# Keys and values of the second attention drawn during the first maxima of the first, and key stacking ordered by part

## The chip, the cores and the metric

The kernel runs on all 8 cores of one Trainium2 chip, one batch element on each. The metric is the device time of the slowest core, in microseconds.

## What is computed

A decoder of four blocks on 100 tokens of width 128, each block an attention to 1,444 context rows and a feed-forward stage. The change touches the first attention and the preparation of the second. Per core, in short:

```python
# x: (100, 128) tokens; ctx: (1444, 128); H = 16 heads of width HD = 8
def attend0(x, ctx):                     # block 0
    q, k, v = split(x_norm @ Wq0.T + bq0), split(ctx @ Wk0.T + bk0), split(ctx @ Wv0.T + bv0)
    p = softmax(where(mask == 0, OFF, q @ k.T))      # mask (100, 1444)
    return x + tanh(g_xattn[0]) * (join(p @ v) @ Wo0.T + bo0)
# block 0 feed-forward, then block 1: its keys and values of the context depend on ctx alone
k1 = split(ctx @ Wka1 + bka1)            # "keys1"
v1 = split(ctx @ Wva1 + bva1)            # "values1"
# block 1 attends to the context and to the tokens themselves; blocks 2 and 3 follow
```

## The kernel before

Heads come in four groups of four. For each group TensorE draws the scores twice: once with queries on partitions, in two halves of 722 keys, from which VectorE takes the row maxima, and once with keys on partitions, where the negated maxima enter as additional rows of the queries and ScalarE takes the exponentials. Keys and queries are split into three bf16 parts; the key parts are placed six times on the partitions ("stacked") by DMA, six issues for each half of the early head pairs, and a half's maxima wait for all six. A ring of three two-bank slots of PSUM (banks 0 to 5) passes work from TensorE to ScalarE or VectorE; banks 6 and 7 accumulate the weighted values. The list of steps orders TensorE's work: the maxima of group 0, their row, and then exponentials of one group between the maxima of the next. Keys and values of the second attention are steps of that list too, between the exponentials of groups 1 and 2. "Keepers" are matmuls whose results nobody reads, placed where TensorE would be idle.

Of the kernel before, what the change touches and what calls it, by code (L numbers as in the profile page):

```python
# [32 lines left out]
BANK = 512  # L33
# [150 lines left out]
KEEPERS = {(0, "max", 0, 0, 0): 6, (0, "row", 0): 11, (0, "exp", 0, 0): 2, (0, "max", 2, 0, 0): 3, (0, "exp", 1, 2): 1,  # L184
# [47 lines left out]
def flamingo(nc, A, out):  # L232
    ctx = ExitStack()
    with ctx:
# [170 lines left out]
        def bank(i, parts, cols):  # L405
            return psum[0:parts, i, 0:cols]
# [4 lines left out]
        ring = Ring(sem, "a", (0, 2, 4))  # L411
# [3 lines left out]
        def _(pe):  # L415
# [33 lines left out]
            def keys(layer, half, by):  # L449
                s = ring.fill(pe, ("keys%d" % layer, half), by)  # L450
                for i in range(2):
                    k0 = (2 * half + i) * KQ
                    m = mm(bank(s + i, D, KQ), W["ka1"] if layer else keys0_weights[:, :], ctxT[:, k0:k0 + KQ])
                m.then_inc(ring.full, 1)

            def values(layer, half):
                if (layer, half) == (0, 0):

                    pe.wait_ge(sem("accumulators_set"), 1)
                    s, full = 6, sem("first_values_drawn")  # L460
                else:
                    s, full = ring.fill(pe, ("values%d" % layer, half), "act"), ring.full
                for k, c in enumerate(range(8) if half == 0 else range(8, NCH)):
                    m = mm(bank(s + k // 4, ROWS[c], BANK)[:, k % 4 * D:k % 4 * D + D],
                           ctxT[:, c * CK:c * CK + ROWS[c]], W["va1" if layer else "v0"])
                m.then_inc(full, 1)

# [20 lines left out]
            def attention(layer):  # L488
# [3 lines left out]
                for step in STEPS[layer]:  # L492
                    kind = step[0]
                    use = (layer,) + step
                    if kind == "max":
                        _, g, i, half = step
                        s = ring.fill(pe, use, "dve")
                        keep_clock(KEEPERS.get(use, 2 if (layer, g) == (0, 0) else 0), s)
# [26 lines left out]
                    elif kind == "row":  # L525

                        s = ring.fill(pe, use, "dve")
                        keep_clock(KEEPERS.get(use, 0), s)
                        pe.wait_ge(sem("max_ready"), GROUPS * layer + step[1] + 1)
                        mm(psum[STACK:128, s, 0:T], mx[:, :], ident[0:T, 0:T]).then_inc(ring.full, 1)  # L530
                    elif kind == "exp":
                        _, g, cp = step
                        s = ring.fill(pe, use, "act")
                        keep_clock(KEEPERS.get(use, 0), s)
                        if cp == 0:
                            pe.wait_ge(sem("shift_placed"), GROUPS * layer + g + 1)
                            if g == 0:
                                pe.wait_ge(sem("shift_ones_placed"), 5 if layer else 1)
                                if layer == 0:
                                    pe.wait_ge(sem("mask_rows_placed"), 1)  # L540
                                    pe.wait_ge(sem("identb_loaded"), 16)
# [8 lines left out]
                    elif kind == "weigh":  # L550
                        source, g = step[1], step[2]
                        d = drawn + probs.index(step[1:])
                        if g == 0 and source == "exp" and step[3] == 0:

                            if layer == 0:
                                pe.wait_ge(sem("first_values_copied"), 1)
                            ring.after_emptied(pe, ("values%d" % layer, 1))
# [39 lines left out]
                    elif kind == "norm":  # L597
                        if step[1:] == (0, 0):
                            pe.wait_ge(sem("norms_loaded"), 16)
                            ring.after_emptied(pe, ("context", 1))  # L600
                        norm(*step[1:])
                    elif kind == "keys1":
                        if step[1] == 0:
                            pe.wait_ge(sem("context1_loaded"), 16)
                        keys(1, step[1], "act")
                    elif kind == "values1":
                        values(1, step[1])
                    elif kind == "slot_weights" and step[1] == 0:
                        pe.wait_ge(sem("layer2_loaded"), 16)
                        s = ring.fill(pe, step, "act")  # L610
                        pe.transpose(bank(s, D, D), W["f1wv"], ident)
                        for k, row in enumerate((W["lnlg"], W["lnlb"])):
                            mm(bank(s + 1, D, D + 2)[:, D + k:D + k + 1], row[0:1, :], ones[0:1, 0:1])
                        mm(bank(s + 1, 1, D), W["f1bv"], W["f1wo"]).then_inc(ring.full, 1)
                    elif kind == "slot_weights":
                        ring.after_emptied(pe, ("slot_weights", 0))
                        s = ring.fill(pe, step, "act")
                        mm(bank(s, D, D), slot_weights[:, :], W["f1wo"]).then_inc(ring.full, 1)
                    elif kind == "slots_turned":
                        pe.wait_ge(sem("layer1_loaded"), 16)  # L620
                        pe.wait_ge(sem("slots_scaled"), 1)
                        s = ring.fill(pe, step, "dve")
                        pe.transpose(bank(s, D, NSLOT), slots_scaled[:, :], ident[0:NSLOT, 0:NSLOT])
                        mm(bank(s + 1, D, 1), slots_scaled[:, :], ones[0:NSLOT, 0:1]).then_inc(ring.full, 1)
                    elif kind == "slots_bias":
                        ring.after_emptied(pe, ("slots_turned",))
                        s = ring.fill(pe, step, "dve")
                        mm(bank(s, NSLOT, 1), W["f1w1b"], small[:, 8:9])
                        for k in range(3):
                            m = mm(bank(s + 1, D, 3 * NSLOT)[:, k * NSLOT:(k + 1) * NSLOT],  # L630
                                   W["f1whh"][:, k * D:(k + 1) * D], slotsT)
                        m.then_inc(ring.full, 1)
                    elif kind == "ternary":
                        pe.wait_ge(sem("ternary_sums"), 1)
                        s = ring.fill(pe, step, "dve")
                        mm(bank(s, 128, 2), ones[:, :], tern[:, 0:2]).then_inc(ring.full, 1)
# [37 lines left out]
            for half in range(2):  # L674
                pe.wait_ge(sem("context_loaded_%d" % half), 16)
                keys(0, half, "dve")
            stack_queries(0)
            pe.wait_ge(sem("first_loaded"), 16)
            for half in range(2):
                values(0, half)  # L680
# [361 lines left out]
        def _(act):  # L1042
# [11 lines left out]
            def copy_values(layer, half):  # L1054
                if (layer, half) == (0, 0):
                    act.wait_ge(sem("first_values_drawn"), 1)
                    s = 6
                else:
                    s = ring.take(act, ("values%d" % layer, half), "act")
                def by_head(parts, i, n):  # L1060
                    return bank(s + i, parts, n * D).rearrange("p (c h d) -> p c h d", c=n, h=H)
                if half == 0:
                    i = act.copy(Vo[0:CK, layer, 0:8, :, 0:HD],
                                 slot(s, CK, BANK).rearrange("p a (c h d) -> p (a c) h d", h=H, d=HD))
                    if layer:
                        taken(i)
                    else:
                        i.then_inc(sem("first_values_copied"), 1)
                else:
                    act.copy(Vo[0:CK, layer, 8:NCH - 1, :, 0:HD], by_head(CK, 0, 3))  # L1070
                    taken(act.copy(Vo[0:LAST, layer, NCH - 1, :, 0:HD],
                                   bank(s, LAST, BANK)[:, 3 * D:4 * D].rearrange("p (h d) -> p h d", h=H)))
# [22 lines left out]
            def attention(layer):  # L1095
                probs = [step for step in STEPS[layer] if step[0] in ("exp", "own_exp")]
                drawn = layer * 24
                for step in STEPS[layer]:
# [33 lines left out]
                    elif kind == "keys1":  # L1132
                        half = step[1]
                        s = ring.take(act, step, "act")
                        k0, k1 = half * 2 * KQ, (half + 1) * 2 * KQ
                        pair = "p (a k) -> p a k"
                        if half == 0:

                            for h in range(2):
                                act.wait_ge(sem("early_keys_stacked_%d" % h), 16 * 6)  # L1140
                            act.wait_ge(sem("late_keys_stacked"), 16 * 6)
                            act.wait_ge(sem("mask_rows_placed"), 1)
                        act.activation(keys1[:, k0:k1].rearrange(pair, a=2), slot(s, D, KQ), ACT.Identity,
                                       bias=W["bka1"][:, 0:1])
                        i = act.activation(kparts[:, 0, k0:k1].rearrange(pair, a=2), slot(s, D, KQ), ACT.Identity,
                                           bias=W["bka1"][:, 0:1])
                        taken(i)
# [13 lines left out]
                    elif kind == "values1":  # L1161
                        half = step[1]
                        copy_values(1, half)
# [14 lines left out]
            copy_tokens(0)  # L1178
            act.dma_start(mask_rows_in, A["mask_rows"]).then_inc(sem("mask_rows_loaded"), 16)
            act.wait_ge(sem("identb_loaded"), 16)  # L1180
            act.wait_ge(sem("select_cleared"), 1)
            for r, part in enumerate(QUERY_PART):
                i = act.copy(select[:, part, :, r:STACK:COPIES], identb[:, :].rearrange("p (h d) -> p h d", h=H // 2))
# [19 lines left out]
            act.activation(gates, gates, ACT.Tanh).then_inc(sem("gates_ready"), 1)  # L1203
            attention(0)
# [170 lines left out]
        def _(pool):  # L1375
# [86 lines left out]
            for half in range(2):  # L1462
                k = slice(half * 2 * KQ, (half + 1) * 2 * KQ)
                ring.after_emptied(pool, ("keys1", half))
# [678 lines left out]
        def _(sp):  # L2143
# [30 lines left out]
            for half in range(2):  # L2174
                for part in range(3):
# [5 lines left out]
            load("context1", "context1_loaded")  # L2181
# [11 lines left out]
            for part, ready in ((0, None), (1, "keys1_part1"), (2, "keys1_part2")):  # L2193
                for half in range(2):
                    if ready:
                        sp.wait_ge(sem(ready), half + 1)
                    else:
                        ring.after_emptied(sp, ("keys1", half))
                    stack_keys(1, half, part)
# [119 lines left out]
```

## Time and profile before

| | |
|---|---|
| time, median of 3 | 314.76 us (312.78 to 314.9) |
| the profiled execution's own time | 314.2 us |
| its span, slowest core (core 6) | 312.2 us |
| spans of all cores | 310.1 to 312.2 us |
| TensorE busy | 291.9 us (93%) |
| VectorE busy | 208.7 us (67%) |
| ScalarE busy | 174.2 us (56%) |
| granted clock, core 6 | 0.995; the other cores 1.0 |
| first maximum of half 0 on TensorE, core 2 | 16.11 us |
| first maximum of half 1 on TensorE, core 2 | 20.83 us |
| one keeper on TensorE, start to start | 0.2 us |
| one maximum on VectorE, start to start | 0.83 us |

The span runs from a core's first instruction to its last. Busy shares are means over the whole span; matmuls overlap in the records, so a busy TensorE isn't one at its peak, and keepers count as busy. The granted clock is a share of 2.4 GHz.

### The profile page before, as it was taken

Reading aid. Unit: us, or ns where it says so; the run is one execution under the profiler, and the core shown is the slowest. Engines: PE = TensorE matmul, PEld = TensorE weight load, DVE = VectorE, ACT = ScalarE, POOL = GpSimd, SP = SyncE. Lnnn points to the kernel's source line nnn. Section 1 sums busy time; section 2 is a strip of 40 time slices with the busy share of each in tenths; the row PEclk is TensorE's granted clock in tenths of the full one; section 3 lists DMA queues with packets and bytes.
Section 4 is the critical chain, followed back from the end, with each engine's and each line's share of the span. In section 5 each row is a group of like instructions: output and inputs, shape, how many; then the busy total and the mean of one; then the engine's idle time right before and its main releaser. Section 6 shows DMA issues by size and latency. Waiting matters only on the chain.

```text
span 312.2 us, 5902 instructions; the slowest of 8 cores (310.1 to 312.2 us)
## 1 busy us (share of the span) xinstructions
PE 291.9 (93%) x2247; PEld 177.2 (57%) x2247; DVE 208.7 (67%) x502; ACT 174.2 (56%) x357; POOL 118.1 (38%) x150
## 2 busy tenths in 40 slices
PE   7979998999998999999989899999799999999996
PEld 3734665665654546566644364544455666556696
DVE  4667886547546578887746458999999940346552
ACT  4911455566646535546755656899857924144272
POOL 4152929542841858907963594000000000011120
PEclk9989999999999999999999999999999999999999
DMA  7457599613000100000000000000000000488000
GB/s 151 166 144 172 119 369 289 138 47 98 2 0 2 20 0 2 2 3 3 2 0 2 0 0 0 2 0 2 0 0 2 0 0 2 87 245 302 0 3 7
DMA packets 10519, 18.60 MB, mean 60 GB/s; under 512 B 3180, under 2 KB 8984, under 8 KB 9980
## 3 DMA queue, kind: packets, MB, share of 16 engines
q1 hardware_dynamic: 10238, 17.62, 20.0%
q10 hardware_dynamic: 254, 0.61, 0.6%
q8 instruction: 18, 0.29, 0.4%
q14 instruction: 9, 0.07, 0.1%
HBM read 13.59 MB, written 0.05 MB: 44 GB/s over the span
## 4 chain that ended last, share of the span: by engine, by line
PE 65%; DVE 22%; ACT 5%; issue 4%; SPq 2%; DMA 2%; POOL 1%; DVEq 0%; POOLq 0%; ACTq 0%
PE psum L417 61%; DVE M L1946 5%; DVE arena L1959 3%; DVE tops L1623 2%; DVE mask_words L1618 2%; SPq L2165 2%; DVE queries L1655 1%; DMA pack_tokens<-in_tokens 1%; POOL row_stat L1382 1%; ACT arena L1295 1%; DVE hl L1651 1%; PE psum L580 1%; DVE high L1650 1%; DMA arena<-arena 1%; PE psum L423 1%
## 5 line engine op out<-in xcount | busy, mean ns | idle before, releaser
L1112 ACT ACTIVATE arena<-psum 121x800 f32<-121x800 f32 x40 | 33.5, 838 | 45.6 <-PE psum L417 45.6
L1382 POOL TENSOR_TENSOR row_stat<-row_stat,exponents 100x1 f32<-100x1 f32 x9 | 4.9, 545 | 106.7 <-DVE row_stat L1569 106.7
L1618 DVE CUSTOM_DVE_ANT_0 mask_words<-psum,mask_words 100x722 bf16<-100x722 f32 x32 | 28.4, 906 | 15.4 <-PE psum L417 15.3
L417 PE MATMUL psum<-qeff,xkT 128*121 128x400 f32 (+2 forms) x104 | 36.9, 505 | 0.9 <-ACT arena L1295 0.9
L417 PE MATMUL psum<-arena 121*9 121x100 f32 (+4 forms) x888 | 37.3, 252 | 0.0
L417 PE MATMUL psum<-arena,queries 96*100 96x361 bf16 (+1 forms) x144 | 33.0, 322 | 4.4 <-DMA arena<-arena 2.0
L1458 POOL TENSOR_TENSOR rk<-n,exponents 121x16 f32<-121x16 f32 x12 | 35.1, 2924 | 1.0
L417 PE MATMUL psum<-arena,ctxn 121*128 121x400 f32 (+1 forms) x96 | 34.1, 502 | 0.7 <-ACT arena L1307 0.7
L417 PE MATMUL psum<-select,identb 128*128 128x480 bf16 x127 | 32.9, 375 | 0.9 <-DVE tops L1623 0.4
L1295 ACT ACTIVATE arena<-psum,kbias,rk 121x100 f32<-121x100 f32 x88 | 29.7, 444 | 6.9 <-PE psum L417 6.9
L417 PE MATMUL psum<-queries,arena 104*121 104x200 bf16 (+3 forms) x200 | 30.4, 252 | 1.0 <-DVE queries L1655 1.0
L417 PEld LDWEIGHTS psum<-arena 121*9 121x9 f32 (+4 forms) x888 | 25.1, 97 | 10.5 <-issue 7.7
L1623 DVE TENSOR_REDUCE tops<-psum 100x1 f32<-100x722 f32 x32 | 27.3, 904 | 5.5 <-PE psum L417 5.3
L417 PEld LDWEIGHTS psum<-qeff,xkT 128*121 128x121 f32 (+2 forms) x104 | 18.0, 182 | 18.4 <-issue 12.4
L1307 ACT ACTIVATE arena<-arena 121x800 f32<-121x800 f32 (+2 forms) x26 | 22.1, 868 | 8.9 <-DVE arena L1981 8.6
L417 PE MATMUL psum<-pack_norms,xkT 128*121 128x512 f32 (+2 forms) x52 | 26.8, 609 | 0.2
L417 PEld LDWEIGHTS psum<-queries,arena 104*121 104x121 bf16 (+3 forms) x200 | 23.0, 134 | 6.7 <-issue 1.8
L417 PEld LDWEIGHTS psum<-arena,queries 96*100 96x100 bf16 x144 | 14.5, 126 | 19.2 <-issue 6.1
L417 PEld LDWEIGHTS psum<-arena,ctxn 121*128 121x128 f32 (+1 forms) x96 | 17.6, 190 | 13.0 <-issue 1.5
L1400 POOL MEMSET arena<- 8x722 f32 (+3 forms) x40 | 17.6, 488 | 17.7 <-DVE queries L1655 8.8
L1981 DVE TENSOR_TENSOR arena<-arena,psum 121x800 f32<-121x800 f32 (+2 forms) x26 | 23.9, 982 | 0.1
L1946 DVE TENSOR_TENSOR M<-M,arena 121x800 f32<-121x800 f32 (+2 forms) x22 | 21.1, 989 | 0.4
(414 smaller groups left out, 469.6 us busy)
## 6 DMA issues: line engine op xcount, KB each, us to landing
arena<-in_expert_W SPq DMA_DIRECT2D x2, 2048.0 KB, 15.7
arena<-arena SPq DMA_DIRECT2D x18, 180.5 KB, 3.8
pack_layer<-in_layer SPq DMA_DIRECT2D x1, 2757.0 KB, 16.7
pack_layer<-in_layer SPq DMA_DIRECT2D x1, 1681.5 KB, 10.2
arena<-arena SPq DMA_DIRECT2D x12, 90.2 KB, 2.2
ctxT<-in_ctxT SPq DMA_DIRECT2D x2, 361.0 KB, 6.1
pack_layer<-in_layer SPq DMA_DIRECT2D x1, 696.5 KB, 19.5
ctxn<-in_ctx SPq DMA_DIRECT2D x1, 665.5 KB
```

Source lines behind the costliest of these rows:

```text
L417: return pe.matmul(o, l, r, start=start, stop=stop, skip_group_check=True)
L1112: taken(act.activation(P3[0:CK, d % PROBS, :, :], slot(s, CK, GW), ACT.Exp))
L1295: i = act.activation(S_all[0:r, c, h * T:(h + 1) * T], bank(s + k // 4, r, GW)[:, k % 4 * T:(k % 4 + 1) * T], ACT.Identity, scale=rk[0:r, ...
L1307: act.activation(scores, scores, ACT.Exp).then_inc(sem("probs2_ready"), 1)
L1382: pool.tensor_tensor(row_stat[0:T, 1:2], row_stat[0:T, 0:1], exponents[0:T, 0, 0:1], ALU.pow).then_inc(sem("deviation_inverted"), 1)
L1400: i = pool.memset(pieces[:, pair, :], value)
L1458: pool.tensor_tensor(rk[0:CK, c, :], means, exponents[0:CK, 0, :], ALU.pow).then_inc(sem("key_norms_ready"), 1)
L1618: last = dve.tensor_tensor_reduce(masked[:, n % 2, :, :], slot(s, T, KQ), mask_rows[:, k0:k0 + 2 * KQ].rearrange("p (a k) -> p a k", a=2), ...
L1623: last = dve.tensor_reduce(tops[:, h, half:half + 1], slot(s, T, KQ), AX.XY, ALU.max)
L1946: i = dve.tensor_tensor(M[0:r, cols], first, S_all[0:r, c, cols], ALU.max)
L1959: i = dve.scalar_tensor_tensor(out=S_all[0:r, c, halved(half)].rearrange(by_head, a=2, q=T), in0=slot(s, r, GW).rearrange("p a (h q) -> p ...
L1981: dve.tensor_tensor(part, part, slot(s, r, GW), ALU.subtract).then_inc(sem("scores_shifted"), 1)
```

## The change

The steps "keys1" and "values1" leave TensorE's list. Their matmuls are cut into seven pieces (`FORWARD`), each placed ahead of a maximum of group 0, of the row of group 0 or of its first exponentials, and write banks 6 and 7, one block after another; ScalarE copies each block out before its own list begins. The keys' first bf16 part is now copied from the f32 keys in SBUF where the step "keys1" stood. The default of two keepers ahead of each maximum of group 0 falls away and the counts are changed. The ring begins at bank 2. On SyncE's queue the stacking transfers of the first attention go part by part, both halves of each, where they went half by half; the pack with the second attention's weights is loaded ahead of them. On ScalarE two of the six selector copies go ahead of the token copy.

```diff
{DIFF}
```

## Rows read from the trace of the kernel before

**Rows 1.** Timeline of TensorE, core 6: start, duration, engine, line, output and inputs.

```profile
42.31 1.40 PE L417 MATMUL psum<-ctxT,pack_context 128*128 128x361 f32 x4
43.63 0.51 PE L417 MATMUL psum<-arena,queries 96*100 96x361 bf16 x2
...
52.44 0.51 PE L417 MATMUL psum<-arena,queries 96*100 96x361 bf16 x2 [0.69 <-ACT arena L1145]
...
61.08 1.93 PE L417 MATMUL psum<-pack_context,ctxT 128*121 128x128 f32 x16
62.84 1.02 PE L417 MATMUL psum<-pack_norms,xkT 128*121 128x512 f32 x2
```

**Rows 2.** Chain that ended last, core 2: start, duration, what.

```profile
10.49 0.65 SPq L2165
...
15.89 1.47 SPq L2165
...
18.69 2.09 DMA arena<-arena
```

More of the change, by code:

```diff
@@ L183 @@
 PARTS3 = [range(0, 4), range(4, 8), range(8, NCH)]
-KEEPERS = {(0, "max", 0, 0, 0): 6, (0, "row", 0): 11, (0, "exp", 0, 0): 2, (0, "max", 2, 0, 0): 3, (0, "exp", 1, 2): 1,
+FORWARD = {(0, "max", 0, 2, 0): (0, 0, 2), (0, "max", 0, 3, 0): (0, 2, 4), (0, "max", 0, 0, 1): (0, 4, 8),
+           (0, "max", 0, 2, 1): (1, 0, 1), (0, "max", 0, 3, 1): (1, 1, 2), (0, "row", 0): (2, 0, 2), (0, "exp", 0, 0): (3, 8, NCH)}
+KEEPERS = {(0, "max", 0, 0, 0): 6, (0, "max", 0, 1, 0): 2, (0, "max", 0, 1, 1): 2, (0, "row", 0): 5, (0, "max", 2, 0, 0): 3, (0, "exp", 1, 2): 1,
            (0, "row", 2): 2, (0, "exp", 2, 0): 1, (1, "row", 0): 1, (1, "exp", 0, 0): 1, (1, "max", 1, 2, 0): 1,
@@ L409, in slot @@
             return psum[0:parts, s:s + 2, 0:cols]
-        ring = Ring(sem, "a", (0, 2, 4))
+        ring = Ring(sem, "a", (2, 4, 0))
         @block.tensor
@@ L447, in stack_queries, with keys, values @@
                     m.then_inc(ring.full, 1)
-            def keys(layer, half, by):
-                s = ring.fill(pe, ("keys%d" % layer, half), by)
+            def keys(half):
+                s = ring.fill(pe, ("keys0", half), "dve")
                 for i in range(2):
                     k0 = (2 * half + i) * KQ
-                    m = mm(bank(s + i, D, KQ), W["ka1"] if layer else keys0_weights[:, :], ctxT[:, k0:k0 + KQ])
+                    m = mm(bank(s + i, D, KQ), keys0_weights[:, :], ctxT[:, k0:k0 + KQ])
                 m.then_inc(ring.full, 1)
-            def values(layer, half):
-                if (layer, half) == (0, 0):
+            def values(half):
+                if half == 0:
                     pe.wait_ge(sem("accumulators_set"), 1)
@@ L461, in values, with forward @@
                 else:
-                    s, full = ring.fill(pe, ("values%d" % layer, half), "act"), ring.full
+                    s, full = ring.fill(pe, ("values0", half), "act"), ring.full
                 for k, c in enumerate(range(8) if half == 0 else range(8, NCH)):
                     m = mm(bank(s + k // 4, ROWS[c], BANK)[:, k % 4 * D:k % 4 * D + D],
-                           ctxT[:, c * CK:c * CK + ROWS[c]], W["va1" if layer else "v0"])
+                           ctxT[:, c * CK:c * CK + ROWS[c]], W["v0"])
                 m.then_inc(full, 1)
+            def forward(use):
+                if use not in FORWARD:
+                    return
+                block, first, last = FORWARD[use]
+                if first in (0, 8):
+                    if block == 0:
+                        pe.wait_ge(sem("first_values_copied"), 1)
+                        pe.wait_ge(sem("context1_loaded"), 16)
+                    else:
+                        pe.wait_ge(sem("forward_copied"), block)
+                if block in (1, 2):
+                    for i in range(first, last):
+                        k0 = (2 * (block - 1) + i) * KQ
+                        m = mm(bank(6 + i, D, KQ), W["ka1"], ctxT[:, k0:k0 + KQ])
+                    complete = last == 2
+                else:
+                    for c in range(first, last):
+                        k = c % 8
+                        m = mm(bank(6 + k // 4, ROWS[c], BANK)[:, k % 4 * D:k % 4 * D + D], ctxT[:, c * CK:c * CK + ROWS[c]],
+                               W["va1"])
+                    complete = last in (8, NCH)
+                if complete:
+                    m.then_inc(sem("forward_drawn"), 1)
             def columns2(c):
@@ L497, in attention @@
                         s = ring.fill(pe, use, "dve")
-                        keep_clock(KEEPERS.get(use, 2 if (layer, g) == (0, 0) else 0), s)
+                        keep_clock(KEEPERS.get(use, 0), s)
+                        forward(use)
                         if i == 0:
@@ L528, in attention @@
                         keep_clock(KEEPERS.get(use, 0), s)
+                        forward(use)
                         pe.wait_ge(sem("max_ready"), GROUPS * layer + step[1] + 1)
@@ L534, in attention @@
                         keep_clock(KEEPERS.get(use, 0), s)
+                        forward(use)
                         if cp == 0:
@@ L552, in attention @@
                         d = drawn + probs.index(step[1:])
[L553 to L557, printed above, removed]
+                        if layer == 0 and g == 0 and step[3] == 0:
+                            ring.after_emptied(pe, ("values0", 1))
+                            pe.wait_ge(sem("forward_copied"), 4)
                         if GROUPS * layer + g >= 2 and source == "exp" and step[3] == 0:
@@ L601, in attention @@
                         norm(*step[1:])
[L602 to L607, printed above, removed]
                     elif kind == "slot_weights" and step[1] == 0:
@@ L675, in _ @@
                 pe.wait_ge(sem("context_loaded_%d" % half), 16)
-                keys(0, half, "dve")
+                keys(half)
             stack_queries(0)
@@ L679, in _ @@
             for half in range(2):
-                values(0, half)
+                values(half)
             attention(0)
@@ L1054, in copy_values @@
             def copy_values(layer, half):
-                if (layer, half) == (0, 0):
-                    act.wait_ge(sem("first_values_drawn"), 1)
+                if layer == 0 and half:
+                    s = ring.take(act, ("values0", 1), "act")
+                else:
                     s = 6
-                else:
-                    s = ring.take(act, ("values%d" % layer, half), "act")
+                    if layer == 0:
+                        act.wait_ge(sem("first_values_drawn"), 1)
                 def by_head(parts, i, n):
@@ L1064, in copy_values @@
                                  slot(s, CK, BANK).rearrange("p a (c h d) -> p (a c) h d", h=H, d=HD))
[L1065 to L1068, printed above, removed]
+                    i.then_inc(sem("forward_copied" if layer else "first_values_copied"), 1)
                 else:
                     act.copy(Vo[0:CK, layer, 8:NCH - 1, :, 0:HD], by_head(CK, 0, 3))
-                    taken(act.copy(Vo[0:LAST, layer, NCH - 1, :, 0:HD],
-                                   bank(s, LAST, BANK)[:, 3 * D:4 * D].rearrange("p (h d) -> p h d", h=H)))
+                    i = act.copy(Vo[0:LAST, layer, NCH - 1, :, 0:HD],
+                                 bank(s, LAST, BANK)[:, 3 * D:4 * D].rearrange("p (h d) -> p h d", h=H))
+                    if layer:
+                        i.then_inc(sem("forward_copied"), 1)
+                    else:
+                        taken(i)
             def place_queries(layer, half):
@@ L1133, in attention @@
                         half = step[1]
-                        s = ring.take(act, step, "act")
                         k0, k1 = half * 2 * KQ, (half + 1) * 2 * KQ
-                        pair = "p (a k) -> p a k"
                         if half == 0:
@@ L1141, in attention @@
                             act.wait_ge(sem("late_keys_stacked"), 16 * 6)
[L1142 to L1147, printed above, removed]
+                            act.wait_ge(sem("forward_copied"), 3)
+                        act.copy(kparts[:, 0, k0:k1], keys1[:, k0:k1]).then_inc(sem("keys1_part0"), 1)
                     elif kind == "gate_exps":
@@ L1162, in attention @@
                         half = step[1]
-                        copy_values(1, half)
                         act.wait_ge(sem("keys1_rest"), half + 1)
@@ L1177, in _ @@
                      ).then_inc(sem("pair_halves_placed"), 1)
-            copy_tokens(0)
-            act.dma_start(mask_rows_in, A["mask_rows"]).then_inc(sem("mask_rows_loaded"), 16)
             act.wait_ge(sem("identb_loaded"), 16)
@@ L1182, in _ @@
             for r, part in enumerate(QUERY_PART):
+                if r == 2:
+                    copy_tokens(0)
+                    act.dma_start(mask_rows_in, A["mask_rows"]).then_inc(sem("mask_rows_loaded"), 16)
                 i = act.copy(select[:, part, :, r:STACK:COPIES], identb[:, :].rearrange("p (h d) -> p h d", h=H // 2))
@@ L1203, in _ @@
             act.activation(gates, gates, ACT.Tanh).then_inc(sem("gates_ready"), 1)
+            act.wait_ge(sem("forward_drawn"), 1)
+            copy_values(1, 0)
+            act.wait_ge(sem("mask_rows_placed"), 1)
+            for half in range(2):
+                act.wait_ge(sem("forward_drawn"), half + 2)
+                act.activation(keys1[:, half * 2 * KQ:(half + 1) * 2 * KQ].rearrange("p (a k) -> p a k", a=2), slot(6, D, KQ),
+                               ACT.Identity, bias=W["bka1"][:, 0:1]).then_inc(sem("forward_copied"), 1)
+            act.wait_ge(sem("forward_drawn"), 4)
+            copy_values(1, 1)
             attention(0)
@@ L1463, in _ @@
                 k = slice(half * 2 * KQ, (half + 1) * 2 * KQ)
-                ring.after_emptied(pool, ("keys1", half))
+                pool.wait_ge(sem("keys1_part0"), half + 1)
                 pool.tensor_tensor(rest1[:, k], keys1[:, k], kparts[:, 0, k], ALU.subtract).then_inc(sem("keys1_rest"), 1)
@@ L2173, in _ @@
             load("first", "first_loaded")
-            for half in range(2):
-                for part in range(3):
+            load("context1", "context1_loaded")
+            for part in range(3):
+                for half in range(2):
                     sp.wait_ge(sem("keys0_part%d" % part), half + 1)
@@ L2180, in _ @@
             sp.wait_ge(sem("padding_set"), 1)
-            load("context1", "context1_loaded")
             load_rows(ctxn, A["ctx"], "context_rows_loaded")
@@ L2191, in _ @@
             load("layer3", "layer3_loaded")
-            for part, ready in ((0, None), (1, "keys1_part1"), (2, "keys1_part2")):
+            for part in range(3):
                 for half in range(2):
[L2195 to L2198, printed above, removed]
+                    sp.wait_ge(sem("keys1_part%d" % part), half + 1)
                     stack_keys(1, half, part)
```

## The prediction

> TensorE bounds the stretch that loses work, a chain of transfers and maxima the one that gains it. In the middle of the first attention TensorE works nearly without gaps. A keys step holds it from 42.31 to 43.63 us, the first values step from 61.08 to 62.84 us [rows 1]. With a second keys step like the first and a second values step of half the matmuls that is 5.3 us. A keys step can also make it wait for ScalarE, 0.69 us at most [rows 1]. The first keys step probably hides behind VectorE, which is in the chain there. I take 4.7 us as gained.
>
> The same 5.3 us of matmuls go into the first maxima. They replace about 18 keepers of 0.2 us, so 1.7 us more work, mostly on the path.
>
> The transfers cost more. Before, half 0's maxima begin at 16.11 us on core 2 and four are drawn before TensorE waits for half 1, until 20.83 us. SyncE issues the twelve transfers from 10.49 to 18.65 us and the last lands 2.09 us later [rows 2]. Issued by part, half 0's last transfer is the eleventh of twelve, so it lands near 20 us, or near 19.5 if the two selector copies moved ahead let the issues start earlier. Then all eight maxima follow. At VectorE's pitch of 0.83 us, with the inserted matmuls, they take 7.3 us where 3.3 remained. So the first exponentials come some 3.5 us later. TensorE also idles 3 us before them; core 6, whose granted clock alone averaged below 1 (0.995), had its longest span. I add 0.5 us for that risk.
>
> The sum: 3.5 and 0.5 us lost, 4.7 gained: 0.7 us faster, 314.0 us.
>
> The strongest way to the other side: the clock falls to its lower level on most cores through the first maxima, 5.5 us lost at the front and only 3.5 gained behind, for 317 us. The opposite surprise is that the issue of 1.47 us [rows 2] shrinks to the usual 0.6 and less is lost, for 311 us.
>
> I predict 314.0 us, range 309.5 to 318.0; faster by over 1% 0.30, within 1% 0.48, slower by over 1% 0.22.

## The result and the profile after

The core of the change as a diff; the calls of `forward(use)` ahead of a row and of the first exponentials, the lines of the old steps, the switch of semaphores in `copy_values` and the waits of SyncE and GpSimd that go with it are left out.

```diff
--- before.py
+++ after.py
@@ -181,7 +181,9 @@
 PLACES, SHIFTS, VALUES2 = (6, 0), (6, 2), (0, 2)
 TOKENS_BEFORE_FFN2 = 6
 PARTS3 = [range(0, 4), range(4, 8), range(8, NCH)]
-KEEPERS = {(0, "max", 0, 0, 0): 6, (0, "row", 0): 11, (0, "exp", 0, 0): 2, (0, "max", 2, 0, 0): 3, (0, "exp", 1, 2): 1,
+FORWARD = {(0, "max", 0, 2, 0): (0, 0, 2), (0, "max", 0, 3, 0): (0, 2, 4), (0, "max", 0, 0, 1): (0, 4, 8),
+           (0, "max", 0, 2, 1): (1, 0, 1), (0, "max", 0, 3, 1): (1, 1, 2), (0, "row", 0): (2, 0, 2), (0, "exp", 0, 0): (3, 8, NCH)}
+KEEPERS = {(0, "max", 0, 0, 0): 6, (0, "max", 0, 1, 0): 2, (0, "max", 0, 1, 1): 2, (0, "row", 0): 5, (0, "max", 2, 0, 0): 3, (0, "exp", 1, 2): 1,
            (0, "row", 2): 2, (0, "exp", 2, 0): 1, (1, "row", 0): 1, (1, "exp", 0, 0): 1, (1, "max", 1, 2, 0): 1,
            (1, "max", 1, 3, 0): 1, (1, "max", 1, 0, 1): 1}
 STEPS = [with_preparations(0), with_preparations(1)]
@@ -408,7 +410,7 @@
         def slot(s, parts, cols):
             return psum[0:parts, s:s + 2, 0:cols]
 
-        ring = Ring(sem, "a", (0, 2, 4))
+        ring = Ring(sem, "a", (2, 4, 0))
 
 
         @block.tensor
@@ -446,24 +448,49 @@
                                    qparts[:, part, :], start=part == 0, stop=part == 2)
                     m.then_inc(ring.full, 1)
 
-            def keys(layer, half, by):
-                s = ring.fill(pe, ("keys%d" % layer, half), by)
+            def keys(half):
+                s = ring.fill(pe, ("keys0", half), "dve")
                 for i in range(2):
                     k0 = (2 * half + i) * KQ
-                    m = mm(bank(s + i, D, KQ), W["ka1"] if layer else keys0_weights[:, :], ctxT[:, k0:k0 + KQ])
+                    m = mm(bank(s + i, D, KQ), keys0_weights[:, :], ctxT[:, k0:k0 + KQ])
                 m.then_inc(ring.full, 1)
 
-            def values(layer, half):
-                if (layer, half) == (0, 0):
+            def values(half):
+                if half == 0:
 
                     pe.wait_ge(sem("accumulators_set"), 1)
                     s, full = 6, sem("first_values_drawn")
                 else:
-                    s, full = ring.fill(pe, ("values%d" % layer, half), "act"), ring.full
+                    s, full = ring.fill(pe, ("values0", half), "act"), ring.full
                 for k, c in enumerate(range(8) if half == 0 else range(8, NCH)):
                     m = mm(bank(s + k // 4, ROWS[c], BANK)[:, k % 4 * D:k % 4 * D + D],
-                           ctxT[:, c * CK:c * CK + ROWS[c]], W["va1" if layer else "v0"])
+                           ctxT[:, c * CK:c * CK + ROWS[c]], W["v0"])
                 m.then_inc(full, 1)
+
+            def forward(use):
+
+                if use not in FORWARD:
+                    return
+                block, first, last = FORWARD[use]
+                if first in (0, 8):
+                    if block == 0:
+                        pe.wait_ge(sem("first_values_copied"), 1)
+                        pe.wait_ge(sem("context1_loaded"), 16)
+                    else:
+                        pe.wait_ge(sem("forward_copied"), block)
+                if block in (1, 2):
+                    for i in range(first, last):
+                        k0 = (2 * (block - 1) + i) * KQ
+                        m = mm(bank(6 + i, D, KQ), W["ka1"], ctxT[:, k0:k0 + KQ])
+                    complete = last == 2
+                else:
+                    for c in range(first, last):
+                        k = c % 8
+                        m = mm(bank(6 + k // 4, ROWS[c], BANK)[:, k % 4 * D:k % 4 * D + D], ctxT[:, c * CK:c * CK + ROWS[c]],
+                               W["va1"])
+                    complete = last in (8, NCH)
+                if complete:
+                    m.then_inc(sem("forward_drawn"), 1)
 
             def columns2(c):
                 return xkT[:, c * CK:c * CK + ROWS[c]] if c < NCH else xkT[:, S2:S2 + T]
@@ -495,7 +522,8 @@
                     if kind == "max":
                         _, g, i, half = step
                         s = ring.fill(pe, use, "dve")
-                        keep_clock(KEEPERS.get(use, 2 if (layer, g) == (0, 0) else 0), s)
+                        keep_clock(KEEPERS.get(use, 0), s)
+                        forward(use)
                         if i == 0:
 
                             if layer:
@@ -550,11 +580,9 @@
                     elif kind == "weigh":
                         source, g = step[1], step[2]
                         d = drawn + probs.index(step[1:])
-                        if g == 0 and source == "exp" and step[3] == 0:
-
-                            if layer == 0:
-                                pe.wait_ge(sem("first_values_copied"), 1)
-                            ring.after_emptied(pe, ("values%d" % layer, 1))
+                        if layer == 0 and g == 0 and step[3] == 0:
+                            ring.after_emptied(pe, ("values0", 1))
+                            pe.wait_ge(sem("forward_copied"), 4)
                         if GROUPS * layer + g >= 2 and source == "exp" and step[3] == 0:
 
                             pe.wait_ge(sem("sums_copied"), GROUPS * layer + g - 1)
@@ -1131,20 +1155,14 @@
                         square_keys(*step[1:])
                     elif kind == "keys1":
                         half = step[1]
-                        s = ring.take(act, step, "act")
                         k0, k1 = half * 2 * KQ, (half + 1) * 2 * KQ
-                        pair = "p (a k) -> p a k"
                         if half == 0:
 
                             for h in range(2):
                                 act.wait_ge(sem("early_keys_stacked_%d" % h), 16 * 6)
                             act.wait_ge(sem("late_keys_stacked"), 16 * 6)
-                            act.wait_ge(sem("mask_rows_placed"), 1)
-                        act.activation(keys1[:, k0:k1].rearrange(pair, a=2), slot(s, D, KQ), ACT.Identity,
-                                       bias=W["bka1"][:, 0:1])
-                        i = act.activation(kparts[:, 0, k0:k1].rearrange(pair, a=2), slot(s, D, KQ), ACT.Identity,
-                                           bias=W["bka1"][:, 0:1])
-                        taken(i)
+                            act.wait_ge(sem("forward_copied"), 3)
+                        act.copy(kparts[:, 0, k0:k1], keys1[:, k0:k1]).then_inc(sem("keys1_part0"), 1)
                     elif kind == "gate_exps":
                         act.wait_ge(sem("layer1_loaded"), 16)
                         act.activation(small[:, 24:25], W["g1"], ACT.Exp, scale=-1.0)
@@ -1175,11 +1192,12 @@
             act.copy(pairs_halved.rearrange(halves, a=2, b=4), by_pair_half(ident))
             act.copy(keys0_weights[:, :].rearrange(halves, a=2, b=4), by_pair_half(W["k0"])
                      ).then_inc(sem("pair_halves_placed"), 1)
-            copy_tokens(0)
-            act.dma_start(mask_rows_in, A["mask_rows"]).then_inc(sem("mask_rows_loaded"), 16)
             act.wait_ge(sem("identb_loaded"), 16)
             act.wait_ge(sem("select_cleared"), 1)
             for r, part in enumerate(QUERY_PART):
+                if r == 2:
+                    copy_tokens(0)
+                    act.dma_start(mask_rows_in, A["mask_rows"]).then_inc(sem("mask_rows_loaded"), 16)
                 i = act.copy(select[:, part, :, r:STACK:COPIES], identb[:, :].rearrange("p (h d) -> p h d", h=H // 2))
             i.then_inc(sem("select_placed"), 1)
 
@@ -1201,6 +1219,15 @@
                 copy_values(0, half)
             act.wait_ge(sem("first_loaded"), 16)
             act.activation(gates, gates, ACT.Tanh).then_inc(sem("gates_ready"), 1)
+            act.wait_ge(sem("forward_drawn"), 1)
+            copy_values(1, 0)
+            act.wait_ge(sem("mask_rows_placed"), 1)
+            for half in range(2):
+                act.wait_ge(sem("forward_drawn"), half + 2)
+                act.activation(keys1[:, half * 2 * KQ:(half + 1) * 2 * KQ].rearrange("p (a k) -> p a k", a=2), slot(6, D, KQ),
+                               ACT.Identity, bias=W["bka1"][:, 0:1]).then_inc(sem("forward_copied"), 1)
+            act.wait_ge(sem("forward_drawn"), 4)
+            copy_values(1, 1)
             attention(0)
 
             load_table(ACT.Gelu_apprx_tanh)
@@ -2171,14 +2198,14 @@
                 columns = slice(half * 2 * KQ, (half + 1) * 2 * KQ)
                 sp.dma_start(ctxT[:, columns], A["ctxT"][:, columns]).then_inc(sem("context_loaded_%d" % half), 16)
             load("first", "first_loaded")
-            for half in range(2):
-                for part in range(3):
+            load("context1", "context1_loaded")
+            for part in range(3):
+                for half in range(2):
                     sp.wait_ge(sem("keys0_part%d" % part), half + 1)
                     stack_keys0(0, half * 2 * KQ, (half + 1) * 2 * KQ, part, "early_keys_stacked_%d" % half)
             for part in range(3):
                 stack_keys0(1, 0, S2, part, "late_keys_stacked")
             sp.wait_ge(sem("padding_set"), 1)
-            load("context1", "context1_loaded")
             load_rows(ctxn, A["ctx"], "context_rows_loaded")
             load("norms", "norms_loaded")
             with nc.allow_non_contiguous_dma(reason="a small mask, keys onto partitions"):
...
```

The changed kernel takes 315.5 us (median of 20 runs, 314.86 to 316.71) against 314.29 us for the kernel before in the same rounds: a ratio of 1.004, with an interval of 1.0028 to 1.0055. It is slower by 0.4%, or 1.2 us, where 0.7 us faster was forecast. Ratios leave out disturbed runs, in which cores of one die show a lower clock and the time is some per cent longer; where a median would contain some, the undisturbed times are given instead.

The page of the changed kernel, core 7:

```profile
span 313.6 us, 5869 instructions; the slowest of 8 cores (309.8 to 313.6 us)
PE 291.1 (93%) x2229; PEld 178.1 (57%) x2229; DVE 209.5 (67%) x502; ACT 174.4 (56%) x357; POOL 118.2 (38%) x150
...
PEclk9889997999999999999999999999999999999999
```

Busy time hardly moved (it was 291.9 us on TensorE), but the granted clock did: besides the start, the seventh slice, 47 to 55 us, shows 7. The mean clock, 1.0 on seven of eight cores before, is now below 1 on all eight:

```profile
core 0: 313.4 us, clock 0.984
core 1: 310.8 us, clock 0.995
core 2: 312.0 us, clock 0.989
core 3: 311.7 us, clock 0.989
core 4: 309.8 us, clock 0.994
core 5: 313.4 us, clock 0.984
core 6: 312.7 us, clock 0.984
core 7: 313.6 us, clock 0.984
```

The chain of core 2 that answers to [rows 2] (start, duration, what):

```profile
10.26 0.65 SPq L2192
...
10.95 1.03 SPq L2192
...
16.48 0.60 SPq L2192
...
17.13 2.09 DMA arena<-arena
...
19.27 3.62 PE psum L419 x26
```

This chain is half 0's stack. The issue near 16 us, which took 1.47 us, now takes 0.60, yet half 0, whose maxima began at 16.11 us before, is complete only at 19.22 us, and TensorE stands idle for 2.85 us:

```profile
15.02 1.39 PE L419 MATMUL psum<-select,identb 128*128 128x480 bf16 x6
19.27 0.51 PE L419 MATMUL psum<-arena,queries 96*100 96x361 bf16 x2 [2.85 <-DMA arena<-arena]
19.61 0.57 PE L419 MATMUL psum<-select,identb 128*128 128x480 bf16 x2
20.02 0.47 PE L419 MATMUL psum<-arena,queries 96*100 96x361 bf16 x2
20.33 0.60 PE L419 MATMUL psum<-pack_context,ctxT 128*121 128x128 f32 x4
```

The last row is the first piece of the moved values. The stretch that answers to [rows 1] lies later on core 2. TensorE's timeline there before, with the second keys step in the last row:

```profile
44.73 0.60 PE L417 MATMUL psum<-ones,pack_norms 1*128 1x1 f32 x4
45.69 0.51 PE L417 MATMUL psum<-arena,queries 96*100 96x361 bf16 x2 [0.36 <-DVE tops L1618]
...
47.63 1.40 PE L417 MATMUL psum<-ctxT,pack_context 128*128 128x361 f32 x4
```

and in the changed kernel, with the keys steps gone:

```profile
45.67 0.34 PE L419 MATMUL psum<-queries,arena 104*121 104x200 bf16 x2
46.43 0.57 PE L419 MATMUL psum<-ones,pack_norms 1*128 1x1 f32 x4 [0.42 <-DVE tops L1645]
48.35 0.84 PE L419 MATMUL psum<-arena,queries 96*100 96x361 bf16 x2 [1.35 <-DVE tops L1645]
49.12 0.86 PE L419 MATMUL psum<-arena 121*9 121x100 f32 x16
```

TensorE used to draw keys here, and its wait for VectorE's maxima was 0.36 us. Now it runs out of work and waits 0.42 and 1.35 us for them, and from 48.35 us the pair of maximum matmuls takes 0.84 us instead of 0.51. All eight cores have this pair of waits (0.42 or 0.43 us, then 1.35). Busy time by stretch on core 2 (stretch, its length, busy time and count on PE, PEld, DVE, ACT, POOL, granted clock, DMA share, GB/s), before:

```profile
16.00:24.00 8.00, 6.36 (x36) 3.58 (x35) 6.03 (x15) 1.08 (x3) 4.55 (x8) 1.00 0.60 159
44.00:56.00 12.00, 10.49 (x119) 6.92 (x118) 8.44 (x25) 5.98 (x10) 10.48 (x7) 1.00 0.98 314
```

and the changed kernel:

```profile
16.00:24.00 8.00, 5.05 (x35) 3.60 (x32) 4.07 (x9) 2.49 (x5) 4.94 (x8) 1.00 0.65 178
...
44.00:56.00 12.00, 9.85 (x84) 6.63 (x72) 8.82 (x32) 3.96 (x7) 8.01 (x5) 0.72 0.95 309
```

A good ruler for both ends is VectorE's placing of the first and of the fourth group's maxima among the queries. Core 2 before:

```profile
26.72 0.57 DVE L1655 TENSOR_TENSOR queries<-hl,pack_tokens 32x400 bf16<-32x400 bf16 x1
...
72.69 0.57 DVE L1655 TENSOR_TENSOR queries<-hl,pack_tokens 32x400 bf16<-32x400 bf16 x1
```

and after:

```profile
29.37 0.57 DVE L1682 TENSOR_TENSOR queries<-hl,pack_tokens 32x400 bf16<-32x400 bf16 x1
...
74.18 0.57 DVE L1682 TENSOR_TENSOR queries<-hl,pack_tokens 32x400 bf16<-32x400 bf16 x1
```

From the fourth placing to the end of the span every core here takes 237.8 to 238.1 us, in both kernels (310.6 - 72.69 and 312.0 - 74.18), so the whole difference lies ahead of it. "Front" below is the time of the first placing, "middle" the time from the first to the fourth. Read on all eight cores of the profiled executions:

| kernel | front, median (range), us | middle, us |
|---|---|---|
| before | 26.65 (26.2 to 28.4) | 46.0 |
| changed | 30.55 (28.6 to 32.4) | 43.3 on six cores, 44.8 on two |

The front of the changed kernel depends on the clock. From the first maximum on TensorE to the first placing it takes 10.1 us on the three cores with a granted clock of 1.00 in 16 to 24 us (19.27 to 29.37 us on core 2), 11.8 us on three with about 0.8, and 12.9 and 13.1 us on the two with 0.64 and 0.61.

### The profile page after: what moved, and what is told of

The parts are those of the page before. It is cut to its first block, busy times and chain, and to the rows that moved or that the text cites. A ratio compares the mean times of both kernels' runs of the same rounds, so it can differ in the third digit from the quotient of the medians.

```text
span 313.6 us, 5869 instructions; the slowest of 8 cores (309.8 to 313.6 us)
## 1 busy us (share of the span) xinstructions
PE 291.1 (93%) x2229; PEld 178.1 (57%) x2229; DVE 209.5 (67%) x502; ACT 174.4 (56%) x357; POOL 118.2 (38%) x150
## 4 chain that ended last, share of the span: by engine, by line
PE 65%; DVE 21%; ACT 4%; issue 4%; SPq 2%; DMA 2%; POOL 1%; DVEq 0%; ACTq 0%; POOLq 0%
PE psum L419 62%; DVE M L1973 5%; DVE arena L1986 3%; DVE tops L1650 2%; SPq L2192 2%; DVE mask_words L1645 2%; DVE queries L1682 1%; DMA pack_tokens<-in_tokens 1%; POOL row_stat L1409 1%; ACT arena L1322 1%; DVE hl L1678 1%; PE psum L608 1%; DVE high L1677 1%; DMA arena<-arena 1%; PE psum L425 1%
## 5 line engine op out<-in xcount | busy, mean ns | idle before, releaser
L1650 DVE TENSOR_REDUCE tops<-psum 100x1 f32<-100x722 f32 x32 | 27.3, 904 | 5.5 <-PE psum L419 5.3
L419 PE MATMUL psum<-select,identb 128*128 128x480 bf16 x109 | 27.7, 371 | 0.5 <-DVE tops L1650 0.4
```

Source lines behind the costliest of these rows:

```text
L419: return pe.matmul(o, l, r, start=start, stop=stop, skip_group_check=True)
L1650: last = dve.tensor_reduce(tops[:, h, half:half + 1], slot(s, T, KQ), AX.XY, ALU.max)
```

## The experiments

**The order of the transfers undone** (e1_by_half). Everything else of the change stays.

```diff
-            for part in range(3):
-                for half in range(2):
+            for half in range(2):
+                for part in range(3):
                     sp.wait_ge(sem("keys0_part%d" % part), half + 1)
```

> The changed kernel with one thing undone: the stacking transfers go half by half again. If the order of the transfers is what holds up the front, half 0's maxima start near 16.4 us instead of 19.3, the first exponentials' queries are placed 2 to 3 us earlier (near 27 us instead of 29.4 on a core whose clock doesn't fall), no core's clock falls in 16 to 24 us, and the time is 311.5 us, 4 less than the changed kernel's 315.5. If the front is late because of the matmuls put between the maxima, the placing moves by under 0.5 us and the time stays within 1 us of 315.5.

Undisturbed times: 312.03 and 312.43 us, two of four runs; ratio to the kernel before 0.990 (0.9815 to 0.9979), where the changed kernel has 1.004. The fronts are 27.0 to 28.0 us, median 27.5: 3.1 us earlier than in the changed kernel. Core 2:

```profile
16.08 0.51 PE L419 MATMUL psum<-arena,queries 96*100 96x361 bf16 x2
```

```profile
16.00:24.00 8.00, 7.16 (x43) 5.09 (x43) 6.16 (x15) 2.72 (x6) 4.73 (x8) 1.00 0.63 165
44.00:56.00 12.00, 9.51 (x106) 6.35 (x106) 8.84 (x26) 4.99 (x9) 10.20 (x7) 0.86 0.99 269
```

The first clock fall is gone from every core; the second is still there (0.86), and the middle is still 43.3 us on seven cores. So the order holds up the front and the late fall does not come from the order. All the rest of the change (the matmuls between the maxima, the pack loaded ahead, the selector copies, not separated here) makes the front 0.8 us later than before when the transfers go half by half.

**The waits of the middle filled** (e2_gap_filled). 15 matmuls of 288 columns into unread columns of bank 7, ahead of the ring's wait.

```diff
+            def fill_gap(n):
+                for _ in range(n):
+                    mm(psum[:, 7, 208:496], identb[:, :], select[:, 0, 0:3, :])
...
                     use = (layer,) + step
+                    fill_gap({(0, "max", 2, 2, 0): 2, (0, "affine"): 2, (0, "max", 2, 0, 1): 11}.get(use, 0))
```

> The changed kernel with 15 short matmuls that nobody reads (0.12 us each at full clock) in TensorE's waits between 44 and 48.4 us, where a keys step stood before. If the empty waits left by the keys step bring the clock down at 48 us, the granted clock stays 1.00 from 46 to 58 us on nearly all cores, the spans fall by 1.6 us and the time is 314.0. If the clock isn't what costs there, because ScalarE and VectorE set the pace of that stretch, the time stays within 0.4 us of 315.5.

313.69 us, ratio 0.9948 (0.9916 to 0.9979), where 314.0 had been expected. The front is as late as in the changed kernel (median 30.5), the middle is 41.6 us on all eight cores. Core 0 by stretch:

```profile
16.00:24.00 8.00, 4.95 (x34) 3.60 (x32) 3.95 (x9) 2.15 (x4) 4.64 (x8) 1.00 0.69 181
44.00:56.00 12.00, 11.29 (x142) 7.52 (x142) 10.51 (x36) 5.63 (x9) 7.89 (x5) 1.00 0.99 319
```

TensorE got more work in this stretch and the middle became 1.7 us shorter on the cores with 43.3, 3.2 us on those with 44.8. The late fall is a loss of its own, and filling the waits removes it. (The profiled execution took 316.36 us for another reason: on cores 2 and 3 the granted clock fell to 0.81 behind 280 us, and what follows the fourth placing took 242.1 and 242.2 us for 237.9. This fall, far behind the changed steps, isn't explained.)

**Both waits filled** (e3_both_filled). As the one before, with 17 keepers ahead of the first maximum for 6.

```diff
-KEEPERS = {(0, "max", 0, 0, 0): 6, ...
+KEEPERS = {(0, "max", 0, 0, 0): 17, ...
```

> The kernel with the filled waits at 44 to 48.4 us, and 17 instead of 6 keepers in the wait for half 0's stack (16.4 to 19.3 us). If the clock's two falls are worth 1.5 us each on the slowest core, the clock is 1.00 on nearly all cores throughout and the time is 312.5 us; what is left of the front's lateness, 2.3 us, stays. If the front's lateness is the clock alone, the queries of group 0 are placed near 27 us; if the clock costs nothing, the time is 315.5.

313.77 us, ratio 0.9944 (0.9906 to 0.9983): 1.3 us above what was expected, and no faster than with the middle alone filled. The profiled execution shows why. Six cores have a clock of 1.0 and spans of 308.8 to 309.4 us, about a microsecond below the 309.9 to 310.5 of four cores that had the first fall with the front unfilled. But two other cores set the time. Core 2 still had the fall (311.6 us, front 32.1), and core 5 got its context late:

```profile
9.33 3.01 PE L419 MATMUL psum<-ctxT,basis 128*128 128x361 f32 x8
...
21.34 0.51 PE L419 MATMUL psum<-arena,queries 96*100 96x361 bf16 x2 [1.25 <-DMA arena<-arena]
```

With the clock held on its other cores, the front is still 29.3 to 30.0 us (median 29.5) against 26.65 before: the front's lateness is not the clock alone, and the order costs 2.0 us of it at full clock (29.5 against 27.5 with the order undone).

**The order alone, in the kernel before** (e4_before_by_part). The loops of the first experiment exchanged the other way in the old kernel.

> The kernel before, with one thing of the change alone: the stacking transfers go part by part. If the order costs by itself, half 0's maxima start near 19.5 us, the queries of group 0 are placed 1.5 to 2 us later than before (28.5 us on an undisturbed core), the clock falls on several cores between 18 and 24 us, and the time is 317 us against 314.3. If the order is harmless, since the later of the two halves bounds both orders, the time is within 0.5 us of 314.3.

318.7 us, ratio 1.010 (1.0045 to 1.0155). All eight cores fall in the front and all fronts are late, 30.1 to 32.4 us (median 31.35). Core 2, the first maxima and the stretches:

```profile
20.43 0.84 PE L417 MATMUL psum<-arena,queries 96*100 96x361 bf16 x2 [3.79 <-DMA arena<-arena]
```

```profile
16.00:24.00 8.00, 4.21 (x15) 2.05 (x13) 1.87 (x5) 1.70 (x5) 5.16 (x8) 0.71 0.58 153
44.00:56.00 12.00, 10.58 (x111) 6.42 (x109) 9.37 (x36) 6.27 (x9) 6.04 (x12) 1.00 0.96 298
```

28.5 us had been expected of a core without the fall, and there was none such; the time is 1.7 us above what was expected. The direction is that of the theory, and part of the size has another cause: the issue near 16 us is still long here, 1.0 to 1.8 us on the eight cores (1.76 on core 2, where the changed kernel has 0.60), so the first maximum comes at 20.43 us and not at 19.27. The middle is 46.0 us, as before, with no fall there: the order touches only the front.

**Order undone and middle filled** (e5_half_and_gap): the first two experiments together.

> The changed kernel with the transfers half by half again and the 15 short matmuls in TensorE's waits between 44 and 48.4 us. If the order of the transfers and the clock's fall near 48 us are separate losses that add up, the granted clock is 1.00 on nearly all cores from start to end, their spans are 307 us, and the time is 310.5 us, 1.5 us below the kernel with the order alone undone (312.2). If the two are one loss seen twice, the time is 312.2 again.

309.08 us, ratio 0.9823 (0.9798 to 0.9849), 1.4 us below what was expected. In the profiled execution, the slowest of the five (312.47 us), seven cores have a clock of 1.0, and the spans of these are 306.3 to 307.9 us; core 2 got its context late and sets the time (310.7 us, front 31.2). Fronts have a median of 27.3 us, the middle is 41.6 us on every core. Core 1:

```profile
16.00:24.00 8.00, 6.89 (x43) 5.05 (x44) 6.20 (x15) 2.34 (x4) 4.30 (x7) 1.00 0.66 154
44.00:56.00 12.00, 11.49 (x131) 7.78 (x131) 8.74 (x26) 5.86 (x11) 10.24 (x7) 1.00 0.96 274
```

Core 2, with its late context:

```profile
10.30 4.19 PE L419 MATMUL psum<-ctxT,basis 128*128 128x361 f32 x8 [2.65 <-DMA ctxT<-in_ctxT]
```

The two losses are separate and add up: the fronts are those with the order undone (27.3 and 27.5 us), the middle is that with the waits filled. On the median core this is 0.7 us later and 4.4 us less than before, 3.7 us; the time fell by 5.6. The rest is the slowest core: in eleven of the twelve runs of the kernel before on this chip one or more cores had a clock of 0.995 or less, and the slowest span was 311.9 us or more, while in four of these five runs every core was at 0.999 or above and the slowest span was 306.9 to 307.3.

**The changed kernel once more** (e6_changed_again), beside the last one on the same chip.

> The changed kernel itself, to stand beside the others on one chip. If the differences read so far are the kernel's own and not a chip's, each core's clock falls once near 48 us and some cores' also before 24 us, the spans are 310 to 314 us and the time is 315.5 us or a little above, 1 us or less from the kernel before.

315.93 us against 314.69 before, ratio 1.004 (1.0021 to 1.0059), the same as in the first comparison. The clock is below 1 on all cores, in 16 to 24 us and in 44 to 56 us on each of them.

## Why the prediction was wrong

The forecast was 0.7 us faster; the kernel became 0.4% slower, 315.5 against 314.29 us. The main cause: stacking the keys part by part holds up the first maxima, and the waits that the change leaves on TensorE bring its clock down twice, at those first maxima and again behind the place of the old keys steps; together these take back more than the 4.4 us that the move of keys and values earns. With the transfers half by half again and 15 short matmuls that nobody reads in the later waits, the same kernel takes 309.08 us, a ratio of 0.9823 (0.9798 to 0.9849) to the kernel before, instead of 1.004. The order alone undone gives 0.990 (0.9815 to 0.9979), the later waits alone filled 0.9948 (0.9916 to 0.9979).

Two times of VectorE measure the stretches: when it places the first group's maxima among the queries, and how long from there to the placing of the fourth group's.

- **What the move gains behind the first maxima: the step that failed.** 4.7 us were taken as gained for two keys steps and two values steps. The saving in work was nearly right: with the later waits filled and the clock held, the time from the first to the fourth group's placing fell from 46.0 to 41.6 us, by 4.4. But the changed kernel gained only 2.7 us on six cores (43.3 us) and 1.2 on two (44.8), because the clock fell there, and the prediction had put that at nothing. Once the keys steps are gone, TensorE waits 0.42 and 1.35 us for VectorE's maxima (just ahead of 48.35 us on core 2), and then it has half its clock, 1.2 for 2.4 GHz, for some microseconds, on all eight cores. The Trainium skill's page "TensorE: Matmul & The Clock Gate", section "HAM oscillation — how this bites in real kernels", tells of a kernel whose engine is back at half rate in every round after waiting for data, and counts half of the slow time as lost. The trace agrees on the price: over 44 to 60 us the granted clock is 0.89 on the six cores and 0.79 on the two, so 0.11 or 0.21 of 16 us, 1.8 or 3.4 us of full clock, is missing, against 1.7 and 3.2 us measured.
- **What the order of the transfers costs at full clock: right in mechanism.** Stacked part by part, the first half of the keys (half 0) is complete one issue before half 1. The first maxima began at 19.27 us instead of 16.11 on core 2, and all eight of group 0 then followed in one go. 3.5 us had been taken for order and inserted matmuls together; the prediction's own terms (7.3 us of maxima where 3.3 remained, beginning near 19.5 or 20 us instead of 20.83) give only 2.7 to 3.2. On core 2, whose clock stayed full, the placing came 2.65 us later (29.37 against 26.72), and with the wait for the stack filled and the clock held six cores placed 2.6 to 3.4 us later than the median before. 2.8 us is their median; 0.8 of it stays when the order alone is undone, so 2 us are the order's.
- **The clock at the first maxima: too small.** 0.5 us had been put for it, as a risk. On core 2 TensorE waits 2.85 us for the stack, on the others 2.5 to 3.2, and in 16 to 24 us the granted clock fell to between 0.61 and 0.81 on five of eight cores. These took 11.8 to 13.1 us from the first maximum to the first placing, the three others 10.1: 1.7 us lost on three cores and 2.8 or 3.0 on two.
- **That the inserted matmuls lie mostly on the path: it depends on the order.** The prediction had 1.7 us more work, net of the keepers they replace. With the order undone and all of them in place, the first placing is only 0.7 to 0.8 us later than before: part of them fill the wait for half 1, which is 0.84 us on core 2 instead of 1.64. Part by part they cost more: among cores with the same granted clock of 0.79, the way from the first maximum to the first placing is 10.4 us in the old kernel with only the order changed, and 11.8 in the changed kernel. How much it would be at full clock, no run shows.
- **The sum.** Median core: 3.9 us later at the first placing, 2.7 us less from there to the fourth, so 1.2 us slower, as the median times are; on the slowest core of the two profiled executions it is 4.0 and 2.7. The forecast had 4.0 lost and 4.7 gained. That the 4.0 came so close to 3.9 is luck, as 3.5 was too much for order and matmuls and 0.5 too little for the clock; the whole miss of 2 us lies in the gain. Of the prediction's rivals, the one for the slower side, 317 us, named the clock at the first maxima on most cores and did not name the fall behind them; it had 5.5 us lost and 3.5 gained. The condition of the one for the faster side, 311 us, came true: the long issue of a transfer shrank from 1.47 to 0.60 us on core 2 (another, near 11 us, took 1.03), and half 0 was complete 1.16 us earlier than with the order alone changed (19.22 against 20.38), but the time did not follow.

## What to carry to other kernels

A step that is taken off a busy engine leaves a wait behind whenever another engine sets the pace there, and on TensorE such a wait can cost more than the step did: here a keys step held TensorE for 1.3 us, and the fall of the clock after the waits cost 1.7 us on six cores and 3.2 on two. Look at the granted clock by stretch before and after, and put unread matmuls where the step stood: here 15 of them, in time that was idle anyway, gave this back on each core. When transfers feed two consumers one after the other, finish what the first one needs first; an order that completes both at once lets the first consumer, and the clock, wait.

## What the runs showed of the hardware that was not expected

Waits of 0.42 and 1.35 us, with matmuls of 0.57 us between them, were enough to lose the full clock around 50 us on all eight cores of the changed kernel, where the kernel before, with waits of 0.38 and 0.36 us there and a keys step behind them, kept it. Yet at the first maxima a single wait of 2.97 us left the clock at 1.00 on core 1 and one of 2.53 us came with a clock of 0.61 in 16 to 24 us on core 6. The length of a wait alone does not tell whether the clock falls.

Busy shares hide it: TensorE was busy 93% of the span in both kernels, and a pair of maximum matmuls counts as busy for 0.84 us at half clock and for 0.51 at full. And with 17 instead of 6 keepers in the wait for the stack besides, which held the clock on six of eight cores at the first maxima, the time did not fall further (313.77 against 313.69 us with the later waits alone filled): the slowest core sets it, and in eight of the ten runs one or more cores still had a span of 311.6 us or above.

One issue of a transfer near 16 us takes 1.1 to 2.0 us on all eight cores before and 1.0 to 1.8 with only the order changed, where most of the others take 0.6. In the changed kernel no issue near 16 us is long, and one near 11 us takes 0.9 to 1.0 on half of the cores. So the long issue went with the rest of the change, the pack loaded ahead and the selector copies among it, and not with the order. Which part of it did that stays open; it was not tried.
